# The last cross-attention and the integers of the feed-forward layer beside self-attention units, batch by batch, on one Trainium2 core

## The diff under test

- X1's batches 0, 1, 2 and the norms and integers of F1's batches 0 and 1 get places beside units 34 to 47. Batch 3 of X1 and batches 2 and 3 of F1's integers go between F1's tiles, the first three convolutions between the last steps of A1.
- The order of the norms becomes `LAST_NORMS`. F1 gets its own buffer of normed tokens (`xf`), X1's steps their own buffers, in the memory of the experts' weights, free by then.
- X1 takes its banks from the rotating three; its output goes out through ACT and is added by POOL, where DVE did both in one. In the units, normalising and rounding are POOL's.
- Convolutions have three banks for two and read `f_xT` without the copy to `f_cur`. The integers take fewer steps: clip and scale in one, no bounds of -128 and 127.
- The result is stored batch by batch.

Core of the diff (of the functions from `scales_dve` on, only the new lines; what they replace is in the kernel above):

```diff
--- before.py
+++ after.py
+LAST_NORMS = ((X1, 0), (F1, 0), (X1, 1), (F1, 1), (X1, 2), (X1, 3), (F1, 2), (F1, 3))
...
+    w |= {(34, "a"): ("cross_k", X1, 0), (34, "c"): ("cross_v", X1, 0)}
+    for b in range(NB - 1):
+        w |= {(38 + 4 * b, "c"): ("turn", X1, b), (39 + 4 * b, "a"): ("cross_q", X1, b),
+              (39 + 4 * b, "b"): ("cross_score", X1, b)}
+    for b in range(NB - 2):
+        w |= {(40 + 4 * b, "a"): ("cross_turn", X1, b), (40 + 4 * b, "b"): ("cross_out", X1, b),
+              (43 + 4 * b, "c"): ("turn", F1, b)}
-MOMENTS_IN = {5: (X0, 0), 9: (X0, 1), 13: (X0, 2), 19: (X0, 3), 33: (A1, 3)}
-NORM_IN = {6: (X0, 0), 10: (X0, 1), 14: (X0, 2), 20: (X0, 3), 34: (A1, 3)}
+EXP_IN = {(39 + 4 * b, "c"): b for b in range(NB - 1)}
+MOMENTS_IN = {5: (X0, 0), 9: (X0, 1), 13: (X0, 2), 19: (X0, 3), 33: (A1, 3), 37: (X1, 0), 40: (F1, 0), 41: (X1, 1),
+              44: (F1, 1), 45: (X1, 2)}
+NORM_IN = {6: (X0, 0), 10: (X0, 1), 14: (X0, 2), 20: (X0, 3), 34: (A1, 3), 38: (X1, 0), 41: (F1, 0), 42: (X1, 1),
+           45: (F1, 1), 46: (X1, 2)}
+INTEGERS_IN = {42: 0, 46: 1}
...
-        f_xT = stk[:].rearrange("p u z h n -> p (u z h n)").bitcast(F32)[:, 0:NB * (S + 2)].rearrange("p (b n) -> p b n", b=NB)
-        f_cur = sb("f_cur", [P, 2, P + 2])
-        f_h, f_hm = probs[:, 0, 0:2], probs[:, 0, 2:4]
+        after_w = w12[:, 4:W_PIECES].rearrange("p a n -> p (a n)")
+        f_xT = after_w[:, 0:NB * (S + 2)].rearrange("p (b n) -> p b n", b=NB)
+        after_w = after_w[:, NB * (S + 2):]
+        xf, x_o = [after_w[:, k * S:(k + 1) * S].rearrange("p (q d) -> p q d", q=QT) for k in range(2)]
+        x_qT, x_pT = [after_w[:, k * S:(k + 1) * S] for k in range(2, 4)]
+        x_p = after_w[:, 4 * S:4 * S + QT * SC].rearrange("p (q k) -> p q k", q=QT)
+        f_h, f_hm = probs[:, 0, 0:3], probs[:, 1, 0:3]
-        f_hmax, f_hscale, f_hback = sb("f_hmax", [P, 2]), sb("f_hscale", [P, 2]), sb("f_hback", [P, 2])
+        f_hmax, f_hinv, f_hscale, f_hback = [sb(f"f_{n}", [P, 3]) for n in ("hmax", "hinv", "hscale", "hback")]
...
+        def cross_exp_act(e, b):
+            e.wait_ge(c["neg"], b + 1)
+            if b:
+                e.wait_ge(*filled(("cross_turn", b - 1)))
+            wait(e, c["sums"], b)
+            for j in range(QT):
+                e.activation(x_p[:, j], x_lg[:, j], ACT.Exp, bias=x_neg[:, j:j + 1], accum_out=x_sum[:, j:j + 1])\
+                    .then_inc(c["probs"], 1)
...
+        def cross_out_act(e, b):
+            key = ("cross_out", b)
+            e.wait_ge(*filled(key))
+            e.wait_ge(c["sums"], b + 1)
+            wait(e, x_done["X1"], b)
+            for j in range(QT):
+                i = e.activation(x_o[:, j], bank_of(key)[:, j * P:(j + 1) * P], ACT.Identity, scale=x_rec[:, j:j + 1])
+            i.then_inc(is_emptied(key), 1)
+        def cross_add_pool(e, b):
+            e.wait_ge(*emptied(("cross_out", b)))
+            xb = x_tile(4 * b, QT)
+            e.tensor_tensor(xb, xb, x_o, ALU.add).then_inc(x_done["X1"], 1)
...
+        def scales_dve(e, b):
+            e.wait_ge(s_xn, norm_number(F1.ln, b) + 1)
+            wait(e, s_xq, b)
+            e.tensor_reduce(f_amax[:], xf, AX.X, ALU.max, apply_absolute_value=True).then_inc(f["amax"], 1)
+            e.wait_ge(f["amax"], b + 1)
+            e.tensor_scalar(f_back[:], f_amax[:], 1e-5, 1.0 / 127.0, ALU.max, ALU.mult).then_inc(f["back"], 1)
+            e.wait_ge(f["back"], b + 1)
+            e.reciprocal(f_scale[:], f_back[:]).then_inc(f["scale"], 1)
+        def integers_of(e, b):
+            e.wait_ge(f["scale"], b + 1)
             for j in range(QT):
+                i = e.tensor_scalar(xf[:, j], xf[:, j], f_scale[:, j:j + 1], ROUND, ALU.mult, ALU.add)
+            i.then_inc(f["n1"], 1)
+            e.wait_ge(f["n1"], b + 1)
+            for j in range(QT):
+                i = e.tensor_scalar(xf[:, j], xf[:, j], -ROUND, f_back[:, j:j + 1], ALU.add, ALU.mult)
+            i.then_inc(s_xq, 1)
+        conv_banks = [bank_st[0][:, 0], bank_st[0][:, 1], bank_st[1][:, 0]]
+        out_banks = [bank_st[1][:, 1], bank_turn[2][:]]
+        f_tb = bank_pv[:].bitcast(BF16)
+        def conv_pe(e, t):
+            b, j = t // QT, t % QT
+            e.wait_ge(*emptied(("normed", norm_number(F1.ln, b))))
+            if t < 3:
+                e.wait_ge(s["probs"], 2 * chunk0[3 * UN])
+            else:
+                e.wait_ge(f["silu"], t - 2)
+            bank = conv_banks[t % 3]
+            for tap in range(3):
+                e.matmul(bank, f_xT[:, b, j * P + tap:j * P + tap + P], f_w1c[:, tap], start=(tap == 0), stop=False)
+            e.matmul(bank, onesb[:], f_cb[:], start=False, stop=True).then_inc(f["conv"], 1)
+        def silu_act(e, t):
+            e.wait_ge(f["conv"], t + 1)
+            if t < 3:
+                e.wait_ge(s["pv"], chunk0[3 * UN])
+            wait(e, f["hm"], t - 2)
+            e.activation(f_h[:, t % 3], conv_banks[t % 3], ACT.Silu).then_inc(f["silu"], 1)
+        def quantize_dve(e, t):
+            k = t % 3
+            e.wait_ge(f["silu"], t + 1)
+            wait(e, f["hq"], t - 2)
+            wait(e, x_done["F1"], t - 2)
+            e.tensor_reduce(f_hmax[:, k:k + 1], f_h[:, k], AX.X, ALU.max, apply_absolute_value=True).then_inc(f["hmax"], 1)
+            e.wait_ge(f["hmax"], t + 1)
+            e.tensor_scalar(f_hinv[:, k:k + 1], f_hmax[:, k:k + 1], 1e-5, 1.0 / 127.0, ALU.max, ALU.mult).then_inc(f["hinv"], 1)
+            e.wait_ge(f["hinv"], t + 1)
+            e.reciprocal(f_hscale[:, k:k + 1], f_hinv[:, k:k + 1]).then_inc(f["hscale"], 1)
+            e.tensor_scalar(f_hback[:, k:k + 1], f_hinv[:, k:k + 1], f_mean[:, 1:2], None, ALU.mult)
+            e.wait_ge(f["hscale"], t + 1)
+            e.tensor_scalar(f_hm[:, k], f_h[:, k], f_hscale[:, k:k + 1], ROUND, ALU.mult, ALU.add).then_inc(f["hm"], 1)
...
+        def last_layers_pe(e):
+            g = 3 * UN - 1
+            cross_turn_pe(e, 2)
+            last_pv_pe(e, g)
+            conv_pe(e, 0)
+            cross_out_pe(e, 2)
+            finish_pe(e, g)
+            conv_pe(e, 1)
+            merge_pe(e, A1, NB - 1)
+            conv_pe(e, 2)
+            for part in range(2):
+                proj_pe(e, A1, NB - 1, part)
+            away[2] = OPEN
+            for t in range(NT):
+                turn_h_pe(e, t)
+                if t == 0:
+                    norm_pe(e, X1.ln, 3)
+                elif t == 1:
+                    cross_q_pe(e, 3)
+                elif t == 2:
+                    cross_score_pe(e, 3)
+                elif t == 4:
+                    cross_turn_pe(e, 3)
+                elif t == 5:
+                    cross_out_pe(e, 3)
+                    norm_pe(e, F1.ln, 2)
+                elif t == 9:
+                    norm_pe(e, F1.ln, 3)
+                if t + 3 < NT:
+                    conv_pe(e, t + 3)
+                out_pe(e, t)
+        def last_layers_act(e):
+            cross_turn_act(e, 2)
+            pv_out_act(e, 3 * UN - 1)
+            cross_out_act(e, 2)
+            merge_act(e, A1, NB - 1)
+            silu_act(e, 0)
+            silu_act(e, 1)
+            integer_act(e, 0)
+            silu_act(e, 2)
+            for t in range(NT):
+                turned_h_act(e, t)
+                if t + 1 < NT:
+                    integer_act(e, t + 1)
+                if t == 0:
+                    norm_act(e, X1.ln, 3)
+                elif t == 1:
+                    cross_q_act(e, 3)
+                elif t == 3:
+                    cross_exp_act(e, 3)
+                elif t == 4:
+                    cross_turn_act(e, 3)
+                elif t == 5:
+                    cross_out_act(e, 3)
+                    norm_act(e, F1.ln, 2)
+                elif t == 9:
+                    norm_act(e, F1.ln, 3)
+                if t + 3 < NT:
+                    silu_act(e, t + 3)
+        def last_layers_dve(e):
+            cross_sum_dve(e, 2)
+            finish_dve(e, 3 * UN - 1)
+            proj_dve(e, A1, NB - 1)
+            moments_dve(e, X1.ln, 3)
+            quantize_dve(e, 0)
+            normalise(e, X1.ln, 3)
+            moments_dve(e, F1.ln, 2)
+            quantize_dve(e, 1)
+            for t in range(NT):
+                if t + 2 < NT:
+                    quantize_dve(e, t + 2)
+                if t == 2:
+                    cross_score_dve(e, 3)
+                elif t == 3:
+                    scales_dve(e, 2)
+                elif t == 4:
+                    cross_sum_dve(e, 3)
+                elif t == 6:
+                    moments_dve(e, F1.ln, 3)
+                elif t == 7:
+                    normalise(e, F1.ln, 3)
+                    scales_dve(e, 3)
+                elif t == 8:
+                    integers_of(e, 3)
+                out_dve(e, t)
+        def last_layers_pool(e):
+            cross_add_pool(e, 2)
+            norm_pool(e, X1.ln, 3)
+            norm_pool(e, F1.ln, 2)
+            normalise(e, F1.ln, 2)
```

(182 more changed lines are left out.)

223 lines of the change are left out of this document (38 added, 185 removed).

## The computation

```python
x = x + _L0_attn_ref(_layernorm(x), ...)     # A0: causal, 16 heads of 8
x = x + _L0_xattn_ref(_layernorm(x), ctx, ctx, ...)
x = x + _L0_ffn_ref(_layernorm(x), ...)      # 8 experts, best two
x = x + _L1_attn_ref(_layernorm(x), ...)     # A1: not causal
x = x + _L1_xattn_ref(_layernorm(x), ctx, ctx, mask, ...)   # X1: one head of 128
x = x + _L1_ffn_ref(_layernorm(x), ...)      # F1

def _L1_xattn_ref(q, k, v, mask, ...):
    qp, kp, vp = q @ kernel_q + bias_q, k @ kernel_k + bias_k, v @ kernel_v + bias_v
    return softmax(qp @ kp.T / sqrt(128) + mask) @ vp

def _L1_ffn_ref(x, w1, conv_w, conv_b, w2):
    # act_quant: scale = 127 / max(max|x| of a token, 1e-5); round(x * scale), -128 to 127, / scale
    # weight_quant: to -1, 0, 1 times the mean of |w|
    h = act_quant(x) @ weight_quant(w1).T    # 128 to 512
    h = depthwise_conv1d(h, conv_w, conv_b)  # 3 taps along the tokens, zeros at both ends
    return act_quant(silu(h)) @ weight_quant(w2).T
```

## Baseline

| | us |
|---|---|
| time, median of 3 | 1020.1 (1012.91 to 1020.37) |
| time of the profiled execution | 1017.27 |
| its span | 1015.5 |
| busy PE / DVE / ACT / POOL | 748.8 / 574.9 / 400.9 / 257.4 |

### Its profile

How to read it: one execution, slowest core, us unless ns; L and a number is a source line. 1 busy time by engine, 2 the same in 40 slices (tenths; PEclk the granted TensorE clock), 3 DMA queues, 4 the chain that set the end, 5 groups by cost and what they waited for, 6 DMA issues and landing times.

```text
span 1015.5 us, 14363 instructions
## 1 busy us (share of the span) xinstructions
PE 748.8 (74%) x4837; PEld 373.1 (37%) x4855; DVE 574.9 (57%) x1526; ACT 400.9 (39%) x612; POOL 257.4 (25%) x477
## 2 busy tenths in 40 slices
PE   3579999989878710899999336878888895724775
PEld 1344545443434610466666221212222223512332
DVE  6676777763443650244444148797899833355554
ACT  1226565655454100122222022467677682211433
POOL 5544455663220147000000373241100001010000
PEclk9778999996778555799999755799999996555998
DMA  6635644462130001111111143021221000000001
GB/s 182 207 125 156 179 136 152 149 173 69 51 93 14 1 28 52 32 34 34 37 34 32 34 143 125 22 68 61 104 64 43 23 1 0 1 0 0 1 1 41
DMA packets 80792, 68.61 MB, mean 68 GB/s; under 512 B 15826, under 2 KB 75474, under 8 KB 80722
## 3 DMA queue, kind: packets, MB, share of 16 engines
q1 hardware_dynamic: 72482, 60.10, 19.0%
q0 software_dynamic: 2048, 4.20, 1.4%
q10 hardware_dynamic: 6192, 3.41, 1.1%
HBM read 37.24 MB, written 29.99 MB: 66 GB/s over the span
## 4 chain that ended last, share of the span: by engine, by line
PE 55%; DVE 19%; issue 8%; POOL 6%; ACT 6%; DMA 3%; SPq 1%; another core or an unknown queue 1%; DVEq 0%; POOLq 0%
DVE mx L526 10%; PE bank_pv L649 9%; PE bank_turn L510 8%; PE bank_st L1516 4%; PE bank_turn L1516 4%; PE bank_turn L1820 4%; PE bank_st L1532 4%; PE bank_st L614 3%; POOL routed_tokens L1457 3%; PE bank_turn L668 2%; PE bank_st L1525 2%; DVE xn L372 2%; PE bank_turn L710 2%; PE bank_turn L448 1%; DMA stk<-stack_kx 1%
## 5 line engine op out<-in xcount | busy, mean ns | idle before, releaser
L526 DVE TENSOR_REDUCE mx<-bank_turn 128x1 f32<-128x512 f32 (+3 forms) x512 | 296.6, 624 | 73.4 <-PE bank_turn L510 38.3
L629 ACT ACTIVATE probs<-bank_st 128x1024 f32<-128x1024 f32 (+4 forms) x288 | 243.3, 882 | 156.3 <-PE bank_st L614 153.8
L510 PE MATMUL bank_turn<-stk 64*128 64x512 bf16 (+4 forms) x768 | 184.2, 320 | 45.3 <-DVE mx L526 32.0
L614 PE MATMUL bank_st<-stk 64*128 64x512 bf16 (+4 forms) x576 | 177.1, 372 | 2.4 <-ACT probs L629 1.7
L649 PE MATMUL bank_pv<-probs,vsl 128*32 128x512 f32 (+4 forms) x1152 | 143.5, 572 | 4.4 <-POOL probs L637 4.1
L510 PEld LDWEIGHTS bank_turn<-stk 64*128 64x128 bf16 x768 | 60.2, 101 | 179.3 <-DVE mx L526 101.5
L1467 POOL DMA_INDIRECT w<-expert_outputs,place_u x32 | 31.5, 983 | 174.4 <-DMA expert_outputs<-probs 165.3
L448 PE MATMUL bank_turn<-ident,xn 128*128 128x128 f32 x80 | 20.2, 401 | 74.5 <-DVE xn L372 73.4
L637 POOL TENSOR_SCALAR_AFFINE_SELECT probs<-probs 128x256 f32<-128x256 f32 x128 | 51.8, 407 | 69.1 <-ACT probs L629 67.5
L538 POOL CAST neg<-mx 128x16 bf16<-128x16 f32 x48 | 9.6, 200 | 228.5 <-DVE mx L526 225.3
L404 POOL TENSOR_TENSOR rstd<-var,mhalf 128x4 f32<-128x4 f32 x24 | 25.3, 1055 | 129.5 <-DVE var L363 129.5
(11 more groups left out here) (249 smaller groups left out, 1132.2 us busy)
## 6 DMA issues: line engine op xcount, KB each, us to landing
stk<-stack_A SPq DMA_DIRECT2D x64, 256.0 KB, 3.1
w<-in_M_w SPq DMA_DIRECT2D x12, 512.0 KB, 4.4
stack_A<-parts SPq DMA_DIRECT2D x15, 384.0 KB, 2.7
stack_A<-fill SPq DMA_DIRECT2D x8, 512.0 KB, 4.7
stk<-stack_X SPq DMA_DIRECT2D x16, 256.0 KB, 2.7
stack_A<-parts SPq DMA_DIRECT2D x15, 256.0 KB, 3.1
routed_tokens<-zero SPq DMA_DIRECT2D x1, 2560.0 KB, 11.1
probs<-routed_tokens SPq DMA_DIRECT2D x40, 64.0 KB, 1.7
```

The costliest lines, as they stand in the source:

```text
L510: mm = e.matmul(o, stk[r, slot, 0, pp, qt * P:(qt + 1) * P], stk[r, slot, 1, pp, 0:keys], start=True, stop=not a.causal)
L526: e.tensor_reduce(o.rearrange("p h q -> p q h"), bank_of((g, m))[:, 0:k * keys].rearrange("p (q h k) -> p q h k", q=len(tiles), h=len(hs)) ...
L614: mm = e.matmul(bank_st[j][0:a.kp, pp, 0:S - q0], stk[r, slot, 1, pp, kt * P:kt * P + a.kp], stk[r, slot, 0, pp, q0:S], start=True, stop=True)
L629: e.activation(probs[0:a.kp, probs_of(g, kt), j:HG:2, 0:n], bank_st[j][0:a.kp, :, 0:n], ACT.Exp, scale=1 / math.sqrt(HD)).then_inc(s["prob ...
```

## Measured

Faster: a run takes 5.8% less time than it did.

The changed kernel takes 958.4 us (median of 4, 953.36 to 965.74) beside 1018.6 us before (median of 4, one execution more than in the table above): 0.942 of the time, interval 0.935 to 0.950, 60 us less. The profiled execution took 958.75 us with a span of 957.0 us. That is inside the range, 10 us above the 948 us forecast.

What follows compares the result with a forecast made beforehand. The end was taken as serial at half clock, the new tiles as PE-bound. 844.2 + 17 + 5 + 72.5 + 5.5 gave 944 us of span, time some 3 us above: 948 us, range 930 to 972.

Steps and rivals of the forecast that it cites:

- The 87 us of serial work go from the end: Between the last self-attention addition (844.2 us) and first convolution (931.36): serial cross-attention, norms and integers move beside self-attention units.
- The self-attention stretch gets 17 us longer, and 5 us more for three early convolutions: Self-attention units: added work costs 17 us, bank waits included; three convolutions in the last projection's gaps cost 5 us.
- The clock: Cross-attention moved beside self-attention: PE's 34.2 us, counted at half clock, would be some 17 us at full.
- The tiles go from 4.65 to 3.5 us, PE-bound: Feed-forward tiles: with a third bank and no copy PE sets the pace, 3.5 us a tile instead of 4.65.
- the store: End of the kernel, after the last tiles: 5.5 us added to the span.
- The last tiles' chain: End of the feed-forward tiles: 8 us, counted within the 72.5 us.
- The two more loads of ScalarE's function table: Feed-forward stretch: two more table loads add 2.5 us, within the 72.5 us.
- The sum: Whole kernel: 844.2 + 17 + 5 + 72.5 + 5.5 = 944 us of span, time some 3 us above: 948 us.
- The way to the other side: Strict-order additions hold banks, stalling each of twelve units over 7 us; tail stays at 0.5 clock: 1030 us; slower 0.02.

## Review

### Why the time came out at 958 and not 948

The main cause of the 60 us gained is the overlap. Before, cross-attention and the integers ran alone for 87.2 us between the last self-attention addition (844.15 us) and the first convolution (931.36 us), at half clock. That stretch is gone, and the self-attention stretch got 48.2 us longer in exchange, so 39.0 us of the 58.5 us of span come from there. The stretch from then to the end, 84.1 us before from the first convolution on, takes 66.3 us, 17.8 us less, though one batch's cross-attention is now worked in it (and three of its convolutions ahead of it); 1.7 us differ ahead of the units. With two banks and the copy of tokens put back and all else kept, the kernel took 969.7 us: third bank and missing copy bring 11 of the 60 us. No kernel was run with the overlap taken out alone, or with the fewer steps of the integers put back. But little work went away: PE, VectorE, ScalarE and GpSimd together are busy 1973.7 us, before 1982.0.

Point by point. The four units are those beside which the cross-attention is worked, 39, 40, 43 and 44. Length, PE's busy time and the rest of the length, in which PE waits, in us over the four, each from one profiled execution:

| kernel | length | PE busy | PE waits | granted clock, unit by unit |
|---|---|---|---|---|
| before | 43.6 | 38.8 | 4.7 | 1.00, 1.00, 1.00, 1.00 |
| changed | 70.5 | 56.0 | 14.5 | 0.82, 0.81, 0.90, 1.00 |
| ScalarE reads the banks out one exponential earlier | 59.7 | 49.2 | 10.5 | 1.00, 1.00, 1.00, 1.00 |
| a quarter of the cross-attention in them, all engines | 56.3 | 45.4 | 10.9 | 1.00, 1.00, 1.00, 1.00 |
| a quarter of it on PE alone | 65.8 | 51.6 | 14.2 | 1.00, 0.79, 0.89, 0.81 |
| a quarter on all engines and the early readout | 53.5 | 46.6 | 7.0 | 0.88, 1.00, 1.00, 1.00 |

- **The 87 us of serial work go from the end**: right. From A1's last addition to the end of the span it was 171.4 us and is 66.3 us.
- **The self-attention stretch gets 17 us longer, and 5 us more for three early convolutions**: this step failed. It got 48.2 us longer: 35.3 us up to the end of unit 45 and 12.9 us in the last two units and the projection. I had summed what each engine gets (about 14 us each) and set it against free time, as if the tasks would slide into gaps. VectorE did get 13.0 us more in this stretch, but PE's busy time grew by 34.3 us, where some 13 and 8.6 for the convolutions had been counted. The pieces are also in a chain across engines: PE fills one of three banks, ScalarE reads it out at its fixed place, and PE's next maxima and scores stand behind that bank. Of the 26.9 us that the four units grew by, 10.4 us are PE's added work at full clock (49.2 us for 38.8), 6.8 us the half clock, and 9.7 us waits of PE. The early readout alone took 3.9 us off these waits, the quartered work 3.6 us, both together 7.5 us. With both, the units are still 10.0 us longer than before: PE is busy 7.8 us more and waits 2.2 us more.
- **The clock**: the sum had PE's work in this stretch at full clock, as from 720 to 800 us it was at 1.00 before. In three of the four units the granted clock was 0.81 to 0.90, part of the time at 1.2 GHz; ahead of the first fall, in unit 39, PE had waited 0.7, 0.6 and 1.3 us. The same work took PE 56.0 us in them and 49.2 us in the kernel with the early readout, at full clock: 6.8 us. That the early readout brought this back is not shown. In the same two executions unit 37, which it does not touch, took 14.52 us at 1.00 without it and 15.97 us at 0.89 with it; and with early readout and a quarter of the work unit 39 was at 0.88, with the quarter alone at 1.00. With only PE's work cut, unit 39 rose to 1.00 and unit 44 fell from 1.00 to 0.81. What decides in which unit the clock falls stays open. The Trainium skill, "TensorE: Matmul & The Clock Gate", section "What's actually happening", says that "the default state is throttled, and activity releases the throttle". The trace agrees: in the serial stretch before, PE was busy 38.6 of 87.2 us, at 0.50, and from 720 to 800 us 70.5 of 80 us, at 1.00.
- **Readouts in order**: the Trainium skill, same page, section "Architectural detail: the array is 16× 32×32, not 1× 128×128", calls ScalarE's queue strictly first in, first out. The trace agrees: in unit 39 the query projection was finished at 743.7 us, ScalarE idled until 744.12, and the projection was read out only at 746.76 us, behind two exponentials and a copy that stand ahead of it in ScalarE's order.
- **The tiles go from 4.65 to 3.5 us, PE-bound**: right, and a little low in gain: 3.29 us. The whole stretch from A1's last addition to the end was to be 78 us (72.5 and 5.5 for the store) and was 66.3 us: 11.7 us better. 2.7 us of this are the store, as only the last batch's quarter is left at the end: 2.75 us from the last addition to the end of the span, before 5.5. The last tiles' chain took 5.2 us after the last convolution for the 8 set aside, and thirteen tiles at 3.29 for 3.5 us give 2.7 us; the rest was not divided further. The two more loads of ScalarE's function table were there, 1.28 us each.
- **The sum**: 26.2 us missed in the self-attention stretch, 11.7 us of it given back by the tail, 1.7 us by the stretch ahead of the units: 12.8 us, from 944.2 us forecast to 957.0 us of span. The time is 1.75 us above the span, for the 3 us counted. The 958 us lie in the range by luck in part, as two errors partly cancelled.
- **The way to the other side**, 1030 us, had banks held by additions in strict order stall each of twelve units by over 7 us, and a tail at half clock. Waits for banks were there, but the four units with cross-attention grew by 5.5 to 8.0 us each, work and clock included, and unit 34 by 4.4; units 36, 37 and 41 did not grow. The tail ran at 0.93: at 0.63 in its first 9 us, at 0.98 after.

What stays open: how the 10.0 us that stay divide among the places, what decides where the clock falls, and how the 12.9 us at A1's end divide.

### What to carry to other kernels

Work moved beside a loop can cost more than its share of busy time: count for each piece who has to read its bank out, what stands ahead of that reader in its own order, and what stands behind the bank. Count PE's added time in full where PE is already busy nine tenths of the loop, as here (38.8 of 43.6 us). A readout placed one long instruction earlier took 3.9 us of waits off four units; the whole time, 955.2 for 958.4 us, did not show it beyond the scatter. Compare stretches at the same granted clock, or take PE's busy time and its waits apart, before an edit is credited with a gain. A third bank and a direct read instead of a copy are worth it where a chain crosses two engines per tile: here 0.66 us of 3.95.

### What the runs showed of the hardware that was not expected

The fall of the clock can repeat and need not. In two executions, of two kernels with the same units, the granted clock was 0.82, 0.81, 0.90 and 1.00 in the same four units, their lengths equal within 0.03 us. In the execution with the early readout, two units that the edit does not touch had another clock than in the changed kernel: unit 34 had 0.82 for 0.75, unit 37 0.89 for 1.00. In front of the fall in unit 37 PE's last waits were 0.8 and 0.6 us, just as in the execution where it did not fall.

GpSimd takes 3.13 us to normalise four tiles of 128x128 that VectorE normalises in 1.11 us.
